# Patch projection of a vision tower by chunks of 128 columns instead of halves of 512

## The edit

A pass now works on one chunk: 128 columns, with the chunk's own part of the bank, so a slot has 76 passes in place of 19, and one semaphore counts the chunks in place of one for each half. A chunk's passes wait for that chunk's copy and extras. In the loop each slot copies the chunks that are three later than before relative to the order of the passes: in slot (i, u) chunks 8i+4u+1 to 8i+4u+4, where the passes are of 8i+4u to 8i+4u+3. The order of SLOT is changed to suit, the prologue takes three chunks ahead of the loop in place of four, and its copies stand between the evacuations of the weights.

```diff
-        SLOT = ["S b", "C 0 3", "C 0 0", "T a", "U b", "C 0 1", "w 0", "Z b", "P b", "C 0 2", "W 0", "N a", "K 0", "X a",
-                "E a", "O b", "C 1 3", "C 1 0", "w 1", "A a", "C 1 1", "H b", "V a", "C 1 2", "W 1", "C 2 0", "J b", "C 2 3",
-                "w 2", "C 2 1", "L b", "C 2 2", "W 2", "C 3 0", "c a", "Y b", "C 3 3", "w 3", "C 3 1", "d a", "F a", "M b",
-                "D a", "I a", "C 3 2", "W 3", "v a", "Q b", "R b", "K 1"]
+        SLOT = ["S b", "C 0 3", "w 0", "T a", "U b", "C 0 0", "Z b", "P b", "N a", "K 0", "X a", "E a", "C 0 1", "C 0 2",
+                "W 0", "O b", "C 1 3", "w 1", "C 1 0", "A a", "H b", "C 1 1", "C 1 2", "W 1", "V a", "C 2 3", "w 2",
+                "J b", "L b", "C 2 0", "C 2 1", "C 2 2", "W 2", "c a", "Y b", "C 3 3", "w 3", "d a", "F a", "M b",
+                "D a", "I a", "C 3 0", "C 3 1", "C 3 2", "W 3", "v a", "Q b", "R b", "K 1"]
+        AHEAD = 3
+        def chunk_of(i, u, place):
+            if i == 0:
+                return AHEAD + 4 * u + place if 4 * u + place <= CHUNKS - AHEAD else CHUNKS * NP
+            return CHUNKS * i + 4 * u + 1 + place
...
-            def token_pass(n, i):
-                half, t = divmod(n, PASSES)
+            def token_pass(p):
+                n, t = divmod(p, PASSES)
+                i, k = divmod(n, CHUNKS)
+                half, m0, c0 = k // 4, CCOL // 2 * (k % 4), CCOL * (k % 4)
                 if t == 0:
-                    pe.wait_ge(*copied.done(CHUNKS * i + 4 * half + 3))
-                    for k in range(2):
-                        pe.wait_ge(*extras[k].done(4 * i + 2 * half + 1))
-                    if begun(i - 1):
+                    pe.wait_ge(*copied.done(n))
+                    pe.wait_ge(*extras[n % 2].done(n // 2))
+                    if k % 4 == 0 and begun(i - 1):
                         pe.wait_ge(*dve_K[half].done(i - 1))
                 rows = slice(0, KROWS if t < 2 * REST else ROWS)
-                ins = pe.matmul(TOK[half][:, :], WT[rows, t, :], area(rows, half, t // REST)[:, :, t % REST, :],
+                ins = pe.matmul(TOK[half][:, c0:c0 + CCOL], WT[rows, t, :],
+                                area(rows, half, t // REST, m0, m0 + CCOL // 2)[:, :, t % REST, :],
                                 start=(t == 0), stop=(t == PASSES - 1))
...
-            FILL = {"T": 4, "P": 1, "V": 3, "L": 5, "D": 1, "I": 4, "Q": 1}
-            FILL_CLS = {"T": 4, "X": 4, "V": 6, "D": 2, "I": 2}
+            FILL = {"T": 15, "P": 4, "V": 13, "L": 20, "D": 4, "I": 16, "Q": 4}
+            FILL_CLS = {"T": PASSES, "X": PASSES, "V": PASSES, "D": PASSES, "I": PASSES}
...
+            def tokens_after(s, i, a, u):
+                end = PASSES * (CHUNKS * i + 4 * u + (4 if i or u else 6))
+                n = end if s == "end" else (FILL_CLS if a is CLS else FILL).get(s, 0)
+                tokens_until(n, end)
+
+            tokens_until(PASSES, PASSES)
```

In ScalarE's prologue, the copy of chunk 0 now stands ahead of the evacuations of the weights, chunk 1 in their middle and chunk 2 behind them; before, chunks 0 to 3 were copied behind all of them, and behind the wait for the constants:

```diff
+            first_copy(0)
+            evacuate(0, VT[:, :], bank[5][:, 0:120])
...
+            first_copy(1)
+            for n in range(4):
+                evacuate(3 + n, wt[0:KROWS, 512 * n:512 * n + 512], bank[n][0:KROWS, :])
...
+            evacuate(8, relb[:, :], bank[7][:, 384:512])
+            first_copy(2)
             act.wait_ge(*consts_done.done(0))
...
-            for k in range(4):
-                for piece in range(C):
-                    stage_C(k, piece, 0)
```

More of the change, by code:

```diff
@@ L285, in vit_tower @@
         extras = [count(f"extras{a}", 32) for a in range(2)]
-        pe_tok = [count(f"pe_tok{h}") for h in range(2)]
+        pe_tok = count("pe_tok")
         dve_K = [count(f"dve_K{h}") for h in range(2)]
@@ L354, in group, with slot @@
             return Group(row, g, u, 4, 4 * g - 3, 1 - u)
-        SLOT = ["S b", "C 0 3", "C 0 0", "T a", "U b", "C 0 1", "w 0", "Z b", "P b", "C 0 2", "W 0", "N a", "K 0", "X a",
[3 rows of a table removed]
-        def slot(i, u, a, b, tokens, more):
+        SLOT = ["S b", "C 0 3", "w 0", "T a", "U b", "C 0 0", "Z b", "P b", "N a", "K 0", "X a", "E a", "C 0 1", "C 0 2",
[3 rows of a table added]
+        AHEAD = 3
[3 more added lines that the diff above has]
+            return CHUNKS * i + 4 * u + 1 + place
+        def slot(i, u, a, b, tokens):
             keep = []
@@ L372, in slot @@
                 elif s in "CWw":
[L373 to L376, removed]
+                    n = chunk_of(i, u, int(w[0]))
+                    if tokens and n < CHUNKS * NP:
+                        keep.append((s, (n, *(int(v) for v in w[1:]))))
                 else:
@@ L385, in run, with iteration @@
         def run(eng, stages, tokens_at=None, last=True):
-            def iteration(i, slots, tokens, more):
+            def iteration(i, slots, tokens):
                 for u, (a, b) in enumerate(slots):
-                    for s, w in slot(i, u, a, b, tokens, more):
+                    for s, w in slot(i, u, a, b, tokens):
                         if s in stages:
@@ L398, in pair @@
                 return (group(i - 1, 0), group(i - 2, 1)), (group(i - 1, 1), group(i - 1, 0))
[L399 to L403, removed]
+            iteration(0, ((CLS, None), (None, None)), True)
+            iteration(1, ((group(0, 0), CLS), (group(0, 1), group(0, 0))), True)
+            for i in range(2, NP):
+                iteration(i, pair(i), True)
             if last:
-                iteration(NP, pair(NP), False, False)
-                iteration(NP, ((None, group(NP - 1, 1)),), False, False)
+                iteration(NP, pair(NP), False)
+                iteration(NP, ((None, group(NP - 1, 1)),), False)
         @block.sync
@@ L421, in load_chunk, with stage_W @@
                         sp.dma_start(raw(n, c), rows_of(n % CHUNKS, n // CHUNKS, c)).then_inc(load[n % RING].sem, 16)
-            def stage_W(k, hy):
-                n = CHUNKS * hy + k
+            def stage_W(n):
                 sp.wait_ge(*copied.done(n))
@@ L434, in _ @@
                 load_chunk(n)
-            for k in range(4):
-                stage_W(k, 0)
+            for n in range(AHEAD):
+                stage_W(n)
             def stage_M(gr):
@@ L453, in load_experts @@
                     .then_inc(w_in[h].sem, 16)
-            sp.wait_ge(*pe_tok[0].done(NP - 1))
-            sp.wait_ge(*pe_tok[1].done(NP - 1))
+            sp.wait_ge(*pe_tok.done(CHUNKS * NP - 1))
             for h in range(2):
@@ L505, in later_constants @@
             def later_constants():
-                pool.wait_ge(*pe_tok[1].done(NP - 1))
-                pool.wait_ge(*pe_tok[0].done(NP - 1))
+                pool.wait_ge(*pe_tok.done(CHUNKS * NP - 1))
                 pool.memset(ones, 1.0)
@@ L554, in stage_M, with stage_C @@
                 rstd(pool_M, 2, mvC, rsC, gr)
-            def stage_C(k, piece, hy):
+            def stage_C(n, piece):
                 if piece < C:
                     return
-                n = CHUNKS * hy + k
                 pool.wait_ge(*load[n % RING].done(n // RING))
@@ L568, in stage_C, with stage_w @@
                     .then_inc(staged.sem, 1)
-            def stage_w(k, hy):
-                n = CHUNKS * hy + k
+            def stage_w(n):
+                k = n % CHUNKS
                 m0 = CCOL // 2 * (k % 4)
                 pool.wait_ge(*staged.done(n))
[L575 to L578, removed]
+                if begun(n - CHUNKS):
+                    pool.wait_ge(*pe_tok.done(n - CHUNKS))
+                if n == 4:
+                    pool.wait_ge(*pe_pro.done(8))
                 for a in range(2):
@@ L581, in stage_w @@
                                  ST[EXTRA * a:EXTRA * a + EXTRA, n % 2, :, :, :]).then_inc(extras[n % 2].sem, 16)
-            for k in range(4):
-                stage_C(k, C, 0)
-                stage_w(k, 0)
+            for n in range(AHEAD):
+                stage_C(n, C)
+                stage_w(n)
             pool.wait_ge(*consts_done.done(0))
@@ L662, in _, with stage_C @@
             act.dma_start(lnb[:, :], bass.AP(ln_b.tensor, 0, [[0, 128], [1, D]])).then_inc(c_loaded.sem, 16)
+            def stage_C(n, piece):
+                if piece == C:
+                    return
+                k = n % CHUNKS
+                if piece == 0:
+                    act.wait_ge(*load[n % RING].done(n // RING))
+                    if begun(n - CHUNKS):
+                        act.wait_ge(*pe_tok.done(n - CHUNKS))
+                px = RAW[0:ROWS, n % RING, :].rearrange("p (m r q) -> p m r q", r=2, q=PATCH)
+                m0 = CCOL // 2 * (k % 4)
+                ins = act.activation(
+                    area(slice(0, ROWS), k // 4, piece, m0, m0 + CCOL // 2).rearrange("p m j r -> p m r j"),
+                    px[:, :, :, REST * piece:min(REST * piece + REST, PASSES)], ACT.Copy)
+                if piece == C - 1:
+                    ins.then_inc(copied.sem, 1)
@@ new lines, in first_copy, with evacuate @@
+            def first_copy(n):
+                for piece in range(C):
```

(54 more changed lines are left out.)

## The program it belongs to

```python
patches = X.reshape(B, C, 8, 28, 8, 28).transpose(0, 2, 4, 1, 3, 5).reshape(B, 64, 2352)
tokens = jnp.einsum('bpi,hi->bph', patches, W) + b
tokens = jnp.concatenate([cls, tokens], axis=1) * pos_embed[None, :, :]
h = tokens
h = h + attention(layernorm(h))      # over the images, 65 batches of 128
h = h + experts(layernorm(h))        # router, top 1024 tokens per expert, gelu MLP, scatter-add
```

## Where the time went without the edit

| quantity | value |
|---|---|
| measured, median of three | 998.42 us |
| the profiled execution's own time | 988.4 us |
| its span | 986.6 us |
| TensorE busy | 756.6 us (77%) |
| VectorE busy | 556.1 us (56%) |
| ScalarE busy | 446.5 us (45%) |
| GpSimd busy | 477.7 us (48%) |
| projection passes (L1352), TensorE busy | 313.2 us |
| copies of chunks on ScalarE (L801), busy | 187.6 us |
| DMA share from 0 to 30 us, 30 to 45 us, 45 to 57 us | 0.90, 0.51, 0.97 |
| granted TensorE clock from 45 to 57 us, 57 to 70 us, 108 to 120 us, 168 to 500 us | 0.50, 0.80, 0.50, 1.00 |

### Profiler output for the unedited kernel

One profiled execution on the slowest core, in us unless ns is written; L12 is line 12 of the kernel. 1 busy time (PEld: TensorE's weight loads), 2 busy tenths in 40 slices (PEclk: granted clock), 3 DMA queues, 4 the chain that ended last, 5 costly groups with the idle time before them and its releaser, 6 DMA issues.

```text
span 986.6 us, 9758 instructions
## 1 busy us (share of the span) xinstructions
PE 756.6 (77%) x2896; PEld 396.9 (40%) x2896; DVE 556.1 (56%) x1238; ACT 446.5 (45%) x730; POOL 477.7 (48%) x488
## 2 busy tenths in 40 slices
PE   0168489999999999999999995625128899788771
PEld 0123235544544554454445543414114455344330
DVE  0210157778778877877787777592687543231110
ACT  0634357656665775666566522321253132222220
POOL 2233444555545554645555322261110768888885
PEclk9778789999999999999999996856556799899896
DMA  9699998898889889888988111000010233343432
GB/s 224 155 207 212 199 208 203 195 217 192 207 196 218 195 206 218 198 191 200 217 191 197 49 31 34 21 12 11 22 14 1 47 53 63 63 66 63 66 38 27
DMA packets 135681, 126.39 MB, mean 128 GB/s; under 512 B 17605, under 2 KB 126013, under 8 KB 135501
## 3 DMA queue, kind: packets, MB, share of 16 engines
q1 hardware_dynamic: 113600, 91.27, 40.1%
q0 software_dynamic: 19488, 33.51, 18.0%
q10 hardware_dynamic: 2540, 0.99, 0.5%
HBM read 87.99 MB, written 12.98 MB: 102 GB/s over the span
## 4 chain that ended last, share of the span: by engine, by line
PE 25%; DVE 24%; POOL 20%; issue 15%; DMA 8%; ACT 5%; SPq 2%; ACTq 1%; DVEq 0%; POOLq 0%
PE bank L1352 10%; POOL out L620 9%; POOL XS L610 6%; DMA XS<-in_x 5%; DVE Y L966 4%; PE bank L1450 3%; DVE stats L916 3%; DVE O L908 3%; DVE XR L908 2%; DVE QT L1041 2%; ACT XS L819 2%; POOL rsB L492 2%; PE bank L1435 2%; PE bank L1481 2%; SPq L421 2%
## 5 line engine op out<-in xcount | busy, mean ns | idle before, releaser
L1352 PE MATMUL bank<-XS,WT 126*128 126x512 f32 (+1 forms) x608 | 313.2, 651 | 33.9 <-DMA XS<-XS 33.9
L801 ACT ACTIVATE XS<-XS 84x1152 f32<-84x1152 f32 (+1 forms) x192 | 187.6, 1027 | 34.7 <-DMA XS<-in_x 32.5
L1352 PEld LDWEIGHTS bank<-XS,WT 126*128 126x128 f32 (+1 forms) x608 | 113.2, 195 | 169.7 <-issue 168.8
L567 POOL COPY XS<-XS 84x1152 f32<-84x1152 f32 x64 | 89.0, 1390 | 82.1 <-DMA XS<-in_x 79.1
L620 POOL DMA_INDIRECT out<-XS x64 | 103.3, 1614 | 26.6 <-issue 18.6
L580 POOL DMA_DIRECT2D XS<-XS x128 | 71.3, 560 | 56.0 <-PE bank L1352 41.1
L610 POOL DMA_INDIRECT XS<-token_rows,XS x64 | 65.0, 1016 | 47.8 <-DVE XS L1244 28.6
L966 DVE TENSOR_TENSOR_SCAN Y<-qdec,XT 128x512 f32<-128x512 f32 (+1 forms) x68 | 78.5, 1175 | 8.4 <-ACT XT L688 8.4
L848 ACT ACTIVATE XS<-bank,VT 128x512 f32<-128x512 f32 x64 | 44.0, 687 | 66.8 <-PE bank L1562 66.8
L1562 PE MATMUL bank<-XS 128*128 128x512 f32 x128 | 69.5, 693 | 1.4 <-ACT XS L688 0.8
L972 DVE SCALAR_TENSOR_TENSOR ET<-Y,ema_c,ET 128x512 f32<-128x512 f32 (+1 forms) x68 | 61.7, 907 | 1.8
(11 more groups left out here) (236 smaller groups left out, 1289.3 us busy)
## 6 DMA issues: line engine op xcount, KB each, us to landing
XS<-in_x SPq DMA_DIRECT2D x192, 392.0 KB
XS<-XS POOLq DMA_DIRECT2D x128, 189.0 KB, 7.6
out<-O SPq DMA_DIRECT2D x16, 256.0 KB, 6.7
token_rows<-XR SPq DMA_DIRECT2D x16, 256.0 KB, 6.9
XS<-in_L_ffn_W SPq DMA_DIRECT2D x16, 256.0 KB, 3.1
XS<-in_L_tok_W SPq DMA_DIRECT2D x1, 1176.0 KB, 9.3
XS<-token_rows,XS POOLq DMA_INDIRECT x65, 2.6
out<-XS POOLq DMA_INDIRECT x64
```

The costliest lines, as they stand in the source:

```text
L567: pool.tensor_copy(ST[0:ROWS, n % 2, :, :, :].rearrange("p m j r -> p m r j"), px[:, :, :, PASSES:PATCH])\
L801: ins = act.activation(area(slice(0, ROWS), k // 4, piece, m0, m0 + CCOL // 2).rearrange("p m j r -> p m r j"), px[:, :, :, REST * piece:m ...
L1352: ins = pe.matmul(TOK[half][:, :], WT[rows, t, :], area(rows, half, t // REST)[:, :, t % REST, :], start=(t == 0), stop=(t == PASSES - 1))
```

## Timing with the edit

New time over old: 0.9667, so faster.

The kernel after took 963.75 us, the median of four runs (962.76 to 965.24), against 997.01 us before (995.05 to 999.37, four runs). The ratio is 0.9667 with a 95% interval from 0.9638 to 0.9696: faster by 33.3 us.

A forecast was written before the change was run, and what follows sets the result against it. TensorE was taken to set the middle's pace, 33.88 us a slot, with DMA close behind at 31.6, so the gain comes from the start: 23.7 and 7.4 us, together 31 off 998.4, giving 967 us, range 950 to 989.

The forecast's parts named there:

- the side forecast with a chance of 0.87: Whole kernel: faster by over 0.5%, chance 0.87.
- the largest term: TensorE's second start wait, row 1 of patches: beginning on the first chunk, not the fourth, gains 23.7 us.
- The change lets it begin on the first chunk, three arrivals of 7.9 us earlier: TensorE's wait before the second row's passes: fourth chunk stands three arrivals behind the first, 23.7 us gained.
- The earlier prologue copies fill 7.4 us of idle DMA: Prologue, 30 to 45 us: earlier copies free raw buffers while DMA is busy only 0.51, gaining 7.4 us.
- Four times as many products cost about the same: Projection passes on TensorE: 128-column products cost 0.95 ns a column, 512-column ones 0.98 ns, so about no change.
- Some slots may wait for a landing; nothing is left for it: Slots with copies leading passes by one chunk: possible waits counted as nothing, four arrivals fitting with 2.3 us spare.
- The strongest rival: Late extras on each of 14 slots: 3 us more each, 42 us lost, 1009 us; slower side's chance 0.09.

## Afterwards

### Why the prediction was right, and where one of its reasons was not

The time was forecast at 967 us from 950 to 989; it is 963.75 us, on the side forecast with a chance of 0.87. That the number came so close is in part luck, as the largest term stood on the wrong mechanism.

**Main cause of the gain: the chunk copies stand later in the fixed order of ScalarE and GpSimd, which, together with passes that need one chunk only, lets the attention work of the first groups start without waiting for loads that nothing needs yet.** A kernel with chunk-wise passes and the new prologue but the copies in their old order, a whole slot ahead, ran at 0.9941 of before; with the later copies as well it is 0.9667. That part is 27 of the 33 us. About 20 of the 27 are the three chunks by which the copies are later: the kernel after with the chunk numbers moved back by three, and a fourth chunk copied ahead of the loop, ran at 0.9873. The other 7 are, by the traces, the new places inside the list: with the old places TensorE had one more wait of 7.10 us, behind a copy on ScalarE.

Before, the first group's tokens were copied out of TensorE's bank (H, on ScalarE) at 114.77 us, right behind the first piece of chunk 12, whose load had landed at 113.58 us; after, they are at 87.80 us. From the timelines of ScalarE and VectorE before:

```profile
113.58 1.29 ACT L801 ACTIVATE XS<-XS 84x1152 f32<-84x1152 f32 x1 [5.22 <-DMA XS<-in_x]
114.77 0.57 ACT L688 ACTIVATE H<-bank 128x512 f32<-128x512 f32 x1
...
116.85 0.29 DVE L1016 TENSOR_TENSOR S<-S,rsum 128x128 f32<-128x128 f32 x1
```

The Trainium skill, page "PSUM — Partial Sum Buffer", section "Engine vs sequencer instructions", calls the queues of ScalarE, VectorE and GpSimd strict FIFO; the trace agrees: the H copy, whose input had been ready since 105.4 us, began only behind that copy, 9.4 us later. These lines also show two limits side by side. The data of the next passes landed at 116.98 us, where the wait of 11.57 us ends, and the softmax that the next attention stage needs (S) was written at 117.14 us, as it comes behind H. To take away the first alone brought nothing, as the next paragraph shows.

**"The change lets it begin on the first chunk, three arrivals of 7.9 us earlier" (23.7 us).** The size was near, the mechanism was not right. The prediction gave the gain to TensorE's finer wait, and took the later copies for a pure risk. Chunk-wise passes alone, with the old order of the copies, ran at 0.9998 (0.9984 to 1.0012), so the finer wait by itself is worth nothing: TensorE does 15 passes early and then waits 12.60 us for the attention stage. Nor is the gain where the prediction put it: the wait was 11.57 us long, and 17.65 us of the lead were won ahead of it. What costs the arrivals is the lead of the copies, by how many chunks they are ahead of the passes in the order of the engines that make them. It was cut by three chunks, as many as the arrivals that the prediction counted at TensorE's wait, and so the size came near. The kernel after with a lead of two chunks instead of one reached the third row of patches 3.7 us later, and with four 21.7 us later. With two it was GpSimd's copy that held up the attention work (a step of the layer norm ran 6.0 us after its input was there), with four ScalarE's copies as well. The two parts need each other all the same. By the order of the list, passes that wait for four chunks can't run with copies one chunk ahead of them, since the copies of the last three stand behind the stages that follow these passes; no run shows it.

**"The earlier prologue copies fill 7.4 us of idle DMA."** Right in kind, too large. The DMA share from 30 to 45 us went from 0.51 to 0.97, and the prologue alone ran at 0.9941, 5.9 us of 997; the third row of patches began 4.7 us earlier, and 4.4 us when the prologue was added to the rest. The term was read from busy shares. By bytes it is smaller: with the prologue alone the DMA moved 200 instead of 121 GB/s in those 15 us, which is, as an estimate, 15 x 79 / 200 = 5.9 us of transfers.

**"Four times as many products cost about the same."** Right. The passes' busy time was 313.2 us and is 314.7 us, and a slot took 33.88 us and takes 33.89 us. The prediction compared a product of 128 columns in another stage with this one of 512; the real pair is closer still, 40 instructions of 128 columns in 4.95 us after, 10 of 512 in 4.96 us before. The Trainium skill, page "Perfetto Trace Analysis", section "Matmuls", says that larger matmuls are more efficient than smaller ones; for these fp32 products the trace does not show it, and the measurement decides.

**"Some slots may wait for a landing; nothing is left for it."** Right. Passes waited for extras 0.42 and 1.82 us in the first slot of the second row, and in the list of waits from 154 to 500 us there is none of a pass for a DMA. The strongest rival, 3 us on each slot and 1009 us, did not happen: a saturated DMA brings four chunks in 31.6 us, less than the 33.9 us of a slot, and the waits of TensorE's products for VectorE and ScalarE in this stretch are of 0.7 us at most.

**The sum.** Two terms were off and their errors nearly cancel: 23.7 us forecast for what brought 27, 7.4 us for what brought 4.4 to 5.9. At the start of the third row the traces show 31.4 us in all, the measured medians 33.3 us. About 2 us of the gain are of a kind that the sum has no term for: after shorter waits TensorE's granted clock in the first slot of the second row was 0.95 in place of 0.78, and the same work kept it busy for 29.34 us in place of 31.29. The difference of 2 us between the traces and the medians stays open; the four runs of before spread over 4.3 us.

### What to carry to other kernels

Where engines work through one common list, a load-dependent copy put a slot ahead of its use makes everything behind it on that engine wait for a load that nobody needs yet. While the DMA is saturated at the start, each chunk of lead costs up to one arrival, here 7.2 us on average, and here it was never given back: the slots behind, which TensorE sets, took 33.9 us in both kernels. Ask of every such copy, on each engine that has a part of it, how late it may stand, and make its consumer fine-grained enough to allow that; here the fine-grained wait alone brought nothing.

To find such a place, look for an engine that waits for an input load directly ahead of an instruction whose own operands have long been there, and follow who waits for that instruction.

### What the runs showed of the hardware

Cutting an fp32 product of 512 columns into four of 128, each with its own weight load, cost no time: 40 instructions took 4.95 us and 10 took 4.96 us, 124 ns and 496 ns each, at a granted clock of 1.00. Weight loads of the passes rose from 113.2 us to 307.2 us of busy time, at 193 ns each in the mean, and stayed hidden. The Trainium skill, page "TensorE: Matmul & The Clock Gate", section "Step-by-step: what each phase is for", says that weight loads are pulled ahead of running matmuls; the trace agrees, as 40 loads of 193 ns would by themselves be 7.7 us, an estimate, and the 40 instructions with their loads took 4.95 us.

A busy share of the DMA isn't proportional to what it moves: 0.51 went with 121 GB/s and 0.97 with 202 GB/s from 30 to 45 us, while in the kernel after 0.97 went with 185 GB/s from 70 to 83 us.
